# Attention scores from turned, scaled queries and blocks of two heads' keys, in place of x times a product of Wq and keys

**Trace summary.** How to read it: one execution, slowest core, us unless ns; L and a number is a source line. 1 busy time by engine, 2 the same in 40 slices (tenths; PEclk the granted TensorE clock), 3 DMA queues, 4 the chain that set the end, 5 groups by cost and what they waited for, 6 DMA issues and landing times.

```text
span 332.9 us, 5093 instructions
## 1 busy us (share of the span) xinstructions
PE 322.4 (97%) x1900; PEld 285.7 (86%) x1900; DVE 225.2 (68%) x533; ACT 162.8 (49%) x334; POOL 120.6 (36%) x122
## 2 busy tenths in 40 slices
PE   6999999999999999999998999999999999999994
PEld 6478898789889898999887899998889998789994
DVE  4679986456758877887696865578675765543680
ACT  3688764435363556564754644325455325542411
POOL 4460013004413652776326643250440525900121
PEclk9999999999999999999999999999999999999999
DMA  5991000070000000000000000000000029000011
GB/s 157 396 339 61 1 2 0 0 253 1 2 0 1 2 0 2 1 1 2 0 1 2 0 0 2 0 2 0 1 2 1 2 71 243 3 0 2 0 66 66
DMA packets 10003, 14.02 MB, mean 42 GB/s; under 512 B 1243, under 2 KB 8825, under 8 KB 9849
## 3 DMA queue, kind: packets, MB, share of 16 engines
q1 hardware_dynamic: 9617, 13.66, 12.8%
q10 hardware_dynamic: 296, 0.01, 0.0%
q0 software_dynamic: 64, 0.01, 0.0%
HBM read 11.58 MB, written 2.10 MB: 41 GB/s over the span
## 4 chain that ended last, share of the span: by engine, by line
PE 73%; DVE 14%; ACT 6%; issue 2%; POOL 2%; DMA 2%; SPq 1%; POOLq 0%; DVEq 0%; ACTq 0%
PE ps L1415 16%; PE ps L1417 15%; PE ps L1416 15%; PE ps L1578 9%; PE ps L1600 5%; PE ps L1580 5%; PE ps L1549 3%; PE ps L1531 2%; DMA rows<-in_L_xattn_null_kv_dram 2%; DVE small L1080 1%; DVE small L1057 1%; DVE pl L1159 1%; PE ps L1767 1%; ACT ck L981 1%; DVE small L1115 1%
## 5 line engine op out<-in xcount | busy, mean ns | idle before, releaser
L576 POOL TENSOR_TENSOR E<-E,small 128x1248 f32<-128x1248 f32 x16 | 36.4, 2277 | 84.9 <-DVE small L1117 84.9
L1578 PE MATMUL ps<-VW,ph 128*128 128x512 f32 x160 | 58.7, 403 | 0.0
L818 ACT ACTIVATE ph<-ps 128x512 fp32r<-128x512 f32 (+1 forms) x48 | 23.6, 526 | 61.4 <-PE ps L1600 61.4
L1580 PE MATMUL ps<-VW,pl 128*128 128x256 f32 x160 | 44.9, 281 | 0.0
L1159 DVE TENSOR_TENSOR pl<-ps,ph 128x512 fp32r<-128x512 f32 (+1 forms) x48 | 27.4, 598 | 20.9 <-ACT ph L818 20.9
L1578 PEld LDWEIGHTS ps<-VW,ph 128*128 128x128 f32 x160 | 30.0, 188 | 6.9 <-issue 0.2
L1415 PE MATMUL ps<-Ah,xnh 128*128 128x390 f32 (+1 forms) x96 | 33.9, 353 | 0.0
L1416 PE MATMUL ps<-Al,xnh 128*128 128x390 f32 (+1 forms) x96 | 33.8, 352 | 0.0
L1417 PE MATMUL ps<-Ah,xnl 128*128 128x390 f32 (+1 forms) x96 | 33.8, 352 | 0.0
L1108 DVE TENSOR_TENSOR E<-ps,small 128x390 f32<-128x390 f32 (+1 forms) x48 | 27.1, 586 | 6.7 <-PE ps L1417 6.0
L570 POOL TENSOR_TENSOR xnl<-xf,xnh 128x512 fp32r<-128x512 f32 x8 | 10.3, 1284 | 56.8 <-ACT xnh L754 56.8
(11 more groups left out here) (201 smaller groups left out, 795.4 us busy)
## 6 DMA issues: line engine op xcount, KB each, us to landing
resid<-in_x_dram SPq DMA_DIRECT2D x4, 512.0 KB, 8.4
Wkv_s<-in_L_xattn_Wkv_dram SPq DMA_DIRECT2D x2, 1024.0 KB, 8.9
w_c<-in_L_ffn_Wc_dram SPq DMA_DIRECT2D x2, 768.0 KB, 7.5
out_dram<-yo SPq DMA_DIRECT2D x3, 512.0 KB, 9.0
wq_raw<-in_L_xattn_Wq_dram SPq DMA_DIRECT2D x1, 1024.0 KB, 9.0
wqT<-in_L_xattn_WqT_dram SPq DMA_DIRECT2D x1, 1024.0 KB, 13.9
Wo_s<-in_L_xattn_Wo_dram SPq DMA_DIRECT2D x1, 1024.0 KB, 17.2
wp_raw<-in_L_ffn_Wp_dram SPq DMA_DIRECT2D x1, 1024.0 KB, 5.9
```

Source lines behind the costliest of these rows:

```text
L576: pool.tensor_tensor(E[:, t % 2, 0:PACK].rearrange("p (h j) -> p h j", h=HEADS), E[:, t % 2, 0:PACK].rearrange("p (h j) -> p h j", h=HEADS ...
L818: act.activation(ph[:, k0:k1, :], ps[:, BT[n % 2], 0:P * (k1 - k0)].rearrange("p (m t) -> p m t", t=P), ACT.Copy).then_inc(p_hi, 1)
L1578: pe.matmul(ps[:, BV, :], ph[:, m, :], VW[b][:, m, :, :].rearrange("p a c -> p (a c)"), start=m == 0, stop=False)
L1580: mm = pe.matmul(ps[:, BV, 0:D], pl[:, m, :], VWh[b][:, m, :], start=False, stop=m == KT - 1)
```

**Starting point.**

| | before |
|---|---|
| time, median of 3 runs | 334.1 us (333.52 to 334.35) |
| profiled execution | 334.73 us, span 332.9 us |
| TensorE (PE) busy | 322.4 us, 97% |
| VectorE (DVE) busy | 225.2 us, 68% |
| ScalarE (ACT) busy | 162.8 us, 49% |
| GpSimd (POOL) busy | 120.6 us, 36% |
| chain that ended last | PE 73%, DVE 14%, ACT 6%, POOL 2% |
| granted TensorE clock | 0.999 of full speed |

**Reference program.**

```
xn = layer_norm(layernorm(x))                    # 2 x 1024 x 256
q  = l2_normalize(heads(xn @ Wq)) * q_scale      # 16 heads of 64
k  = l2_normalize(heads(cn @ Wk), null key) * k_scale   # 78 keys, cn: normalised context
v  = heads(cn @ Wv), null value
a  = softmax(8 * q k^T)
x  = x + tanh(g_xattn) * layer_norm((a v) @ Wo)
x  = x + tanh(g_ffn) * ffn(layernorm(x))         # relu(xc @ Wm^T) @ Wp^T over 1024 of 3072 hidden units,
                                                 # with a stop test after the first step
```

**Patch.** The product of Wq and the keys is gone, and with it the load of a transposed Wq. ScalarE copies each tile's queries to a slot of a ring of eight, GpSimd multiplies them by the inverse norms there, TensorE turns them in two groups of four pairs of heads, and ScalarE and VectorE split them into high and low halves. The keys lie as blocks of two heads (128 rows, 156 columns, zero off the diagonal) and are split by GpSimd. The scores are, for each of eight pairs of heads, three matmuls of 156 columns over 128 rows. The exponentials read the scores straight from PSUM in three pieces. Squares of queries 2 to 6 move from ScalarE to GpSimd. The turns of queries share the two PSUM banks of the turns of probabilities. Only two chunks of xn are kept on chip instead of eight, and the pieces of queries and feed-forward stand at other places in the loop.

```diff
-        Ah = [place(f"Ah{b}", [P, DK, PACK], F32R, o_a + 2 * AB * b) for b in range(B)]
-        Al = [place(f"Al{b}", [P, DK, PACK], F32R, o_a + 2 * AB * b + AB) for b in range(B)]
...
+        xnh, xnl = ([place(f"{name}{c}", [P, DK, QW], F32R, o_chunk + 2 * XN * (1 - c) + XN * a) for c in range(2)]
+                    for a, name in enumerate(("xnh", "xnl")))
...
+        KBh, KBl = ([place(f"{name}{b}", [P, PAIRS, PAIRW], F32R, (o_kb0, o_kb1)[b] + KBB * a) for b in range(B)]
+                    for a, name in enumerate(("KBh", "KBl")))
+        qTh = place("qTh", [P, PAIRS, P], F32R, o_qt)
+        qTl = place("qTl", [P, PAIRS, P], F32R, o_qt + PAIRS * P * 4)
+        qn = [place(f"qn{r}", [P, INNER], F32, o_ring + SLOT * (RING - 1 - r)) for r in range(RING)]
...
-        SG = [(0, 6), (6, 5), (11, 5)]
+        SG = [(0, 3), (3, 3), (6, 2)]
...
+        ON_POOL = range(2, query_of(1))
...
+        HIDDEN = {10: 0, 11: 4, 14: 8, 15: 12}
+        ROWS = {12: 0, 13: 2}
+
+
+        TURNS = [("q", t, g) for t in range(2) for g in range(2)]
+        for t in range(1, TILES + 1):
+            TURNS += [("p", t - 1, 0), ("p", t - 1, 1)]
+            if t + 1 < TILES:
+                TURNS += [("q", t + 1, 0), ("p", t - 1, 2), ("q", t + 1, 1)]
...
+            def cut_keys(b):
+                pool.wait_ge(kb_put, 4 * b + 4)
+                do(pool.tensor_copy(KBh[b][:, :, :], KB[:, b, :, :]))
+                pool.tensor_tensor(KBl[b][:, :, :], KB[:, b, :, :], KBh[b][:, :, :].bitcast(F32),
+                                   ALU.subtract).then_inc(kb_cut, 1)
+
+            def squares(i):
+                pool.wait_ge(q_copied, i + 1)
+                pool.wait_ge(ss_ready, i - 1)
+                pool.tensor_tensor(sq[i % 2][:, :], qn[i % RING][:, :], qn[i % RING][:, :],
+                                   ALU.mult).then_inc(squared_setup, 1)
+
+            def scale_queries(t):
+                if t >= TILES:
+                    return
+                pool.wait_ge(rq_ready, t // CT + 1)
+                pool.wait_ge(q_copied, t + 1)
+                q = qn[t % RING][:, :].rearrange("p (h d) -> p h d", h=HEADS)
+                pool.tensor_tensor(q, q, rq[:, HEADS * t:HEADS * t + HEADS].unsqueeze(2).to_broadcast(
+                    [P, HEADS, HD]), ALU.mult).then_inc(q_scaled, 1)
...
+            cut_keys(0)
+            squares(2)
+            squares(3)
+            cut_keys(1)
             xn_low(2)
+            scale_queries(0)
             xn_low(3)
+            squares(4)
+            scale_queries(1)
+            squares(5)
+            scale_queries(2)
             pool.wait_ge(tanh_done, 1)
...
             for t in range(TILES):
-                if t in (6, 7):
-                    wm_low(t - 6)
-                if t == 10:
+                if t == 11:
                     wp_low(0)
                     wp_low(1)
-                if t in TURN:
-                    xn_low(TURN[t])
                 normalise(t)
+                if t - 1 in TURN:
+                    xn_low(TURN[t - 1])
                 add_attention(t - 2)
+                if t in (8, 9):
+                    wm_low(t - 8)
+                if t:
+                    scale_queries(t + 2)
             for t in range(TILES, TILES + 2):
...
+
+            def queries(i):
 
                 act.wait_ge(pe_q, i + 1)
-                if i > 1:
-                    act.wait_ge(ss_ready, i - 1)
                 b0 = QP[i][0]
-                act.activation(sq[i % 2][:, :], ps[:, b0:b0 + 2, :].rearrange("p b n -> p (b n)"),
-                               ACT.Square).then_inc(squared, 1)
+                q = ps[:, b0:b0 + 2, :].rearrange("p b n -> p (b n)")
+                if i not in ON_POOL:
+                    if i > 1:
+                        act.wait_ge(ss_ready, i - 1)
+                    act.activation(sq[i % 2][:, :], q, ACT.Square).then_inc(squared, 1)
+                if i == 4:
+                    act.wait_ge(kb_cut, B)
+                act.activation(qn[i % RING][:, :], q, ACT.Copy).then_inc(q_copied, 1)
+
+            def queries_high(t, g):
+                if t >= TILES:
+                    return
+                n = NTH["q", t, g]
+                act.wait_ge(pe_pT, n + 1)
+                act.activation(qTh[:, HP * g:HP * g + HP, :], ps[:, BT[n % 2], :].rearrange("p (i t) -> p i t", t=P),
+                               ACT.Copy).then_inc(p_hi, 1)
...
             def exps(t):
-                act.wait_ge(scaled, 3 * t + 3)
-                act.activation(E[:, t % 2, 0:PACK], E[:, t % 2, 0:PACK], ACT.Exp).then_inc(exped, 1)
+                if t == 0:
+                    act.wait_ge(pe_vwp, len(VWJ))
+                for g, (i0, n) in enumerate(SG):
+                    act.wait_ge(pe_scores, 3 * t + g + 1)
+                    act.activation(E[:, t % 2, PAIRW * i0:PAIRW * (i0 + n)], ps[:, BS[g], 0:PAIRW * n],
+                                   ACT.Exp).then_inc(exped, 1)
...
+                exps(t)
                 probs_high(t - 1, 0)
                 probs_high(t - 1, 1)
-                exps(t)
...
+                if t <= LAST_Q:
+                    queries(query_of(t))
                 if n is not None:
                     hidden_high(n)
+                queries_high(t + 1, 0)
...
-            def scale_scores(t, g):
...
-                dve.tensor_tensor(
-                    E[:, t % 2, KEYS * h0:KEYS * (h0 + n)].rearrange("p (h j) -> p h j", h=n),
-                    ps[:, BS[g], 0:KEYS * n].rearrange("p (h j) -> p h j", h=n),
-                    r.unsqueeze(2).to_broadcast([P, n, KEYS]), ALU.mult).then_inc(scaled, 1)
+            def queries_low(t, g):
+                if t >= TILES:
+                    return
+                n = NTH["q", t, g]
+                dve.wait_ge(p_hi, n + 1)
+                dve.tensor_tensor(qTl[:, HP * g:HP * g + HP, :], ps[:, BT[n % 2], :].rearrange("p (i t) -> p i t", t=P),
...
-                scale_scores(t, 1)
-                scale_scores(t, 2)
+                n, y = HIDDEN.get(t), ROWS.get(t)
+                if t - 1 in TURN:
+                    xn_whole(TURN[t - 1])
+                sum_exps(t)
                 probs_low(t - 1, 0)
                 probs_low(t - 1, 1)
-                if t == TPB + 1:
-                    sum_squares(TILES - 1)
+                if n is not None:
+                    hidden_low(n)
+                queries_low(t + 1, 0)
...
                 if n is not None:
                     hidden_low(n + 1)
+                queries_low(t + 1, 1)
                 add_halves(t - 1)
-                if t < TPB:
-                    sum_squares(TPB - 1 + t)
-                elif t == TPB:
-                    dve.wait_ge(ss_ready, TILES - 1)
-                    xc_low(0)
...
+            def turn_queries(t, g):
+                if t >= TILES:
+                    return
+                n = NTH["q", t, g]
+                pe.wait_ge(q_scaled, t + 1)
+                if n == 0:
+                    pe.wait_ge(vb_ready, 2 * len(VG))
+                elif n == 1:
+                    pe.wait_ge(kb_put, 4 * B)
+                else:
+                    pe.wait_ge(p_lo, n - 1)
+                for i in range(HP):
+                    at = P * (HP * g + i)
+                    mm = pe.transpose(ps[:, BT[n % 2], P * i:P * i + P], qn[t % RING][:, at:at + P], ident[:, :])
+                mm.then_inc(pe_pT, 1)
+
             def scores(t, g):
 
-                c, k0, b = t // QT, P * (t % QT), t // TPB
-                h0, n = SG[g]
+                b = t // TPB
+                i0, n = SG[g]
+                if g == 0:
+                    pe.wait_ge(kb_cut, b + 1)
+                    pe.wait_ge(p_lo, NTH["q", t, 1] + 1)
                 if t == 0:
-                    pe.wait_ge(a_lo, len(AJ))
                     pe.wait_ge(vw_lo, len(VWJ))
                 else:
-                    pe.wait_ge(scaled, 3 * t - 2 + g)
-                w = slice(KEYS * h0, KEYS * (h0 + n))
-                for k in range(DK):
-                    mm = three(ps[:, BS[g], 0:KEYS * n], xnh[c][:, k, k0:k0 + P], xnl[c][:, k, k0:k0 + P],
-                               Ah[b][:, k, w], Al[b][:, k, w], k == 0, k == DK - 1)
+                    pe.wait_ge(exped, 3 * t - 2 + g)
+                for i in range(i0, i0 + n):
+                    mm = three(ps[:, BS[g], PAIRW * (i - i0):PAIRW * (i - i0) + PAIRW], qTh[:, i, :], qTl[:, i, :],
+                               KBh[b][:, i, :], KBl[b][:, i, :], True, True)
                 mm.then_inc(pe_scores, 1)
...
-            for n in range(3):
-                wq_times_keys(n)
             queries(3)
-            wq_times_keys(3)
             values_times_wo(0)
-            for n in range(4, 7):
-                wq_times_keys(n)
             values_times_wo(1)
             turn_x(2)
             turn_x(3)
-            wq_times_keys(7)
-            wq_times_keys(8)
             values_times_wo(2)
-            for n in range(9, 12):
```

(176 more changed lines are left out.)

191 lines of the change are left out of this document (67 added, 124 removed).

**After the run.** Run time went up by 11.3%.

The changed kernel takes 372.49 us (median of four runs, 369.66 to 373.46) against 334.23 us; the ratio is 1.113, 95% interval 1.109 to 1.118. The forecast was 326 us and faster.

The account below looks back on a forecast made before the run. TensorE, 97% busy, was taken as the bound: 9.4 us of product and 8 us of scores gone, some 17 us, less 8 us of loop waits and 1 to 4 us at the start; 8 us less, 326 us, range 315 to 339.

Parts of the forecast that it names:

- TensorE's issue time as the path: Whole kernel: TensorE, busy for 97% of the span, bounds it; some 17 us of its work are gone.
- 0.5 us per tile for the scores: Scores: 3.4 us per tile become 1.9 plus 1.1 or 0.8 for turns; 16 tiles give back 8 us.
- 0.42 ns per column: Score matmuls: rate from attention's 256-column matmul, 0.12 us; at 156 columns 0.08 us each, 24 in 1.9 us.
- the 9.4 us of Wq times keys: TensorE's product of Wq with the keys: removed, so 9.4 us of TensorE work go.
- The wait that the forecast named: Loop: turn of next queries waits for the first bank behind VectorE's sums of exponentials; 0.6 us per tile, 8 in all.
- What queues on GpSimd at the start: Start: the keys' cutting and the squares queue on GpSimd, which may return 1 to 4 us of the 9.4.
- The slower case that the forecast gave: Loop: bank waits 1.5 us per tile, 156-column score matmuls 0.147 us, no saving; about 345 us, slower 0.30.

**Why the prediction was wrong.**

The main cause: TensorE, which ran almost without a gap, now waits. Every tile's queries have to pass ScalarE, GpSimd, TensorE, ScalarE and VectorE before the scores, and the in-order lists of those engines place these steps behind other work. TensorE's idle time grew from 10.5 to 38.4 us, 27.9 of the 34.8 us by which the profiled span grew: by 11.8 us at the start, up to the second tile's scores, by 12.2 us in the loop, by 3.8 us after it. With the same operations in another order in those lists, GpSimd's split of the keys after the norm at the start, and five tiles' squares on ScalarE as before, the kernel took 359.8 us in place of 372.5, and an iteration of the loop with nothing to wait for took 11.06 us in place of 12.4. So a third of the loss was placement, shown by runs; the rest is read from traces alone.

- The forecast took TensorE's issue time as the path and gave back 0.5 us per tile for the scores, 8 us in all. That saving does not exist. It had taken 0.42 ns per column down to 156 columns, 0.08 us per matmul; the trace shows 0.11 us, nearly the 0.12 us of 256 columns. 24 of them take 2.7 us, 0.7 less than the 3.4 before, and the new turns take 0.8 us. The iteration without a wait, 11.06 us, is no shorter than the 10.8 us before. The kernel before already had a row that shows where narrower stops paying: eight matmuls of only 4 columns, with a weight load of 128 columns each. They take 0.95 us, and from the second on they start 0.11 us apart, as the ones of 156 columns do:

```profile
304.63 0.95 PE L1767 MATMUL ps<-small,wp_raw 128*128 128x4 f32 x8
```

  The Trainium skill, TensorE: Matmul & The Clock Gate, section LDWEIGHTS (loading the stationary operand), gives a weight load as columns over 1.2 in ns; by that, 128 columns take an estimated 107 ns. The trace agrees with the number for matmuls, 0.111 us between starts at 4 and at 156 columns; that the weight load is what sets this distance, no run shows.
- The forecast counted the 9.4 us of Wq times keys as gone from the path, less 1 to 4 us. The start, up to the second tile's scores, became 11.3 us longer instead, so this part alone was off by some 17 to 20 us of the 46 in all. Part of the product had filled time in which the chunks of xn were being made: with half of it left out of the kernel before, 2.7 of 4.7 us came back, and TensorE then waited for the chunk that the fifth tile's queries need. In the changed kernel with its start repaired those queries begin at 52.2 us, after a wait of 4.9 us, and in the kernel before at 52.7 us, without a wait there.
- The wait that the forecast named, of the turn of the next queries for the first lower half (VectorE's part in splitting a turned group into high and low), was right in kind and size: 6.5 us over ten iterations, 0.65 us each, where 0.6 was forecast. But over the first eight iterations of the loop each takes 1.4 us more than before (12.54 against 11.14 us). Missed was the second wait, for the third group's lower half, 4.4 us in ten iterations, and the chain behind both: row norms, which ScalarE takes from VectorE's variances, stood ahead of the second half of the queries. Moving VectorE's list alone took the two named waits down from 10.9 to 1.2 us, put 8.7 us of waits before the scores in their place and gained nothing (373.6 us, in part by a lower granted clock, 0.959 in place of 0.977); only with the row norms behind the queries did the waits before the scores go.
- What queues on GpSimd at the start was priced at 1 to 4 us. With GpSimd's split of the keys after the norm and five tiles' squares on ScalarE the kernel took 364.2 us in place of 372.5, so about 8 us of the loss stood there, the clock included. GpSimd's instructions held up VectorE's small operations: 1.1 to 2.7 us each for 128 x 12 elements in place of 0.17, each ending with the GpSimd instruction beside it. The Trainium skill, SBUF — State Buffer, section Who interferes with whom, says that VectorE and GpSimd share one pair of ports as an exclusive lock, which VectorE's tensor_scalar can take in its two-port modes, and that a VectorE operation with two SBUF inputs contends with a GpSimd instruction that reads SBUF. The trace agrees in which operations were long and when they ended; the ports themselves no run shows. When GpSimd was made to wait for this norm, the operations took 0.17 us again, but its later work then held up the next links, and the time stayed (370.7 us).
- The clock was not in the forecast. In TensorE's idle time from 41.4 to 47.7 us its granted clock falls to half, 1.2 GHz, and stays there until about 55 us; it falls again soon after a wait of 2.7 us before the first scores. In this window view of the changed kernel (window, us, busy of PE, PEld, DVE, ACT, POOL, then PEclk, DMA, GB/s) TensorE is idle as the clock falls, and then works at half clock. The product of values and Wo at 50.6 us takes 5.5 us, nearly all at half clock, for 14 matmuls that take 3.2 at full clock:

```profile
44.00:46.00 2.00, 0.00 (x0) 0.00 (x0) 1.90 (x4) 0.00 (x0) 1.49 (x1) 0.74 0.00 0
46.00:48.00 2.00, 0.27 (x1) 0.27 (x2) 0.48 (x3) 1.41 (x3) 0.00 (x0) 0.50 0.00 0
50.00:52.00 2.00, 2.00 (x8) 1.73 (x7) 1.97 (x5) 0.00 (x0) 0.00 (x0) 0.50 0.00 0
```

- The slower case that the forecast gave, 345 us, named the right kind of wait, 1.5 us per tile, and no saving in the scores, though at 0.147 us per matmul where 0.11 was measured; it left out the start and the clock.

What stays open: the best rearrangement, with the row norms behind the queries and GpSimd scaling the queries first, took 358.2 us, still 24 us over. In its trace the start holds 4.8 us of the 21.0 us of span, the iterations from tile 1 to 9 3.8 us, and the rest, with the feed-forward and two drops of the clock to half, near 193 and near 306 us, the other 12.4. TensorE idles 15.1 us of that start, against 4.3 before: more than the 9.4 us of the removed product came back as waiting. No run took these apart.

**What to carry to other kernels.**

When one engine is busy for 97% of the time, work removed from it pays only where the data for its next step is already there: look at what its next step waits for. Split a matmul into narrower ones only after reading the distance between starts of narrow ones with a weight load each. A new step that goes round four in-order engines needs its place in every list chosen together; repairing one list moves the wait to the next.

**What the runs showed of the hardware.**

- Matmuls of 128 x 156 with a weight load each start 0.111 us apart in the changed kernel (three take 0.33 us), those of attention with 256 columns 0.12 us and, in the kernel before, score matmuls of 468 columns 0.21 us. From 256 columns down to 156, and to 4 (the row of eight matmuls of the kernel before), the distance hardly changes. Turns are another case: 16 turns of 78 columns in the kernel before take 1.25 us, 0.07 us apart.
- In the changed kernel VectorE's batch-norm statistics ran at their usual length beside GpSimd's split of the keys (1.39 us for four, as before), and in the loop its subtractions from PSUM beside GpSimd's division (1.22 us for two). The long operations of this trace all have their operands in SBUF and are no reductions.
- With TensorE's granted clock at half, 1.2 GHz (0.50 from 80 to 84 us in the changed kernel), the score matmuls of 156 columns start 0.21 us apart; at full clock, 0.11 us. In two stretches of that kernel the clock fell in or just after a wait of TensorE (6.4 and 2.7 us).
